# Gate logits one slot later, and low halves ahead of additions, at the end of image 2 of a metaformer block

## The edit

For image 2 alone, `adds_first` no longer holds in slots 18 to 22, so that there the low half of the next slot goes ahead of the addition, and `gate_logits(3)` moves from behind addition 22 to behind addition 23 and the normalisation that follows it. Images 0 and 1 keep their order.

```diff
 def adds_first(b, slot):
 
-    return b + 1 < B and (11 <= slot < (18 if b + 2 < B else SLOTS - 2) or b > 0 and slot in (1, 2))
+    return b + 1 < B and (11 <= slot < 18 or b > 0 and slot in (1, 2))
...
                 if b + 1 < B:
-                    if slot == 22:
+                    if slot == (22 if b + 2 < B else 23):
                         gate_logits(b + 1)
                     if slot == 23:
                         gate_ranks(b + 1)
```

## What the kernel has to compute

```python
x = x + _L0_conv_ref(_ln_c(x), ...)          # super-token attention
t = _to_tokens(x)
n = _ln_t(t)                                  # normalised over 96 channels
scores = n @ gate_w + gate_b                  # 4 gate logits for each token
probs = softmax(scores); mask = top-2 of probs
masked = probs * mask / sum(probs * mask)
h = gelu(n @ w1[e] + b1[e], approximate=False)   # 96 -> 384, each expert e
y = h @ w2[e] + b2[e]                            # 384 -> 96
t = t + sum over e of masked[e] * y[e]
```

## Baseline

| what | before |
|---|---|
| time, median of 3 | 469.71 us |
| span of the profiled execution | 467.6 us |
| TensorE matmul busy | 457.2 us (98%) |
| VectorE busy | 406.7 us (87%) |
| ScalarE busy | 340.1 us (73%) |
| GpSimd busy | 155.5 us (33%) |
| low half, L1112 | 91 times, mean 1773 ns |
| hidden values, L778 | 100 times, mean 1425 ns |
| granted TensorE clock | 1.000 |

### Profiler output for the unedited kernel

One profiled execution on the slowest core, in us unless ns is written; L12 is line 12 of the kernel. 1 busy time (PEld: TensorE's weight loads), 2 busy tenths in 40 slices (PEclk: granted clock), 3 DMA queues, 4 the chain that ended last, 5 costly groups with the idle time before them and its releaser, 6 DMA issues.

```text
span 467.6 us, 14037 instructions
## 1 busy us (share of the span) xinstructions
PE 457.2 (98%) x5742; PEld 330.4 (71%) x5742; DVE 406.7 (87%) x1094; ACT 340.1 (73%) x323; POOL 155.5 (33%) x297
## 2 busy tenths in 40 slices
PE   9899999999999999999999999999999999999996
PEld 5778766776777876776787876766666656666665
DVE  6687899879899989988899898978999888998886
ACT  1035348787978768778877768778978877999983
POOL 4153137530350882140360742140370840111100
PEclk9999999999999999999999999999999999999999
DMA  8749029053210246034200241025200322342100
GB/s 244 226 156 236 21 33 172 19 94 63 46 32 4 53 53 140 18 70 87 46 18 18 55 52 37 18 55 103 43 21 19 55 50 37 41 64 52 28 18 21
DMA packets 65324, 30.63 MB, mean 66 GB/s; under 512 B 63230, under 2 KB 63366, under 8 KB 64869
## 3 DMA queue, kind: packets, MB, share of 16 engines
q1 hardware_dynamic: 64146, 27.45, 28.7%
q10 hardware_dynamic: 1114, 2.29, 1.5%
HBM read 12.33 MB, written 4.82 MB: 37 GB/s over the span
## 4 chain that ended last, share of the span: by engine, by line
PE 70%; DVE 17%; ACT 5%; issue 4%; POOL 3%; DMA 1%; SPq 0%; DVEq 0%; ACTq 0%; POOLq 0%
PE ps L1451 20%; PE ps L1481 18%; PE ps L1486 8%; PE ps L1457 5%; DVE xt L1128 3%; PE ps L1309 3%; PE ps L1294 3%; DVE hl L1112 3%; PE ps L1271 3%; ACT h L778 3%; PE ps L1473 2%; PE ps L1389 2%; DMA xt<-xtok 1%; DVE xs L1023 1%; DVE st L997 1%
## 5 line engine op out<-in xcount | busy, mean ns | idle before, releaser
L778 ACT ACTIVATE h<-ps 128x1536 f32<-128x1536 f32 (+1 forms) x100 | 142.4, 1425 | 56.0 <-PE ps L1457 55.6
L1112 DVE TENSOR_TENSOR hl<-h,hh 128x1536 f16<-128x1536 f32 (+1 forms) x91 | 160.9, 1773 | 7.2 <-issue 6.9
L786 ACT CAST hh<-h 128x1536 f16<-128x1536 f32 (+1 forms) x91 | 133.3, 1465 | 2.9
L1128 DVE SCALAR_TENSOR_TENSOR xt<-ps,gl,xt 128x96 f32<-128x96 f32 (+1 forms) x400 | 99.8, 309 | 22.6 <-PE ps L1486 17.5
L548 POOL TENSOR_TENSOR x<-xs,x 128x384 f16<-128x384 f32 (+1 forms) x28 | 35.2, 1256 | 217.8 <-ACT x L743 217.8
L1481 PE MATMUL ps<-w_hi,hh 128*128 128x96 f16 x1092 | 104.5, 207 | 0.0
L1481 PE MATMUL ps<-w_lo,hh 128*128 128x96 f16 x1092 | 103.8, 206 | 0.0
L1481 PEld LDWEIGHTS ps<-w_hi,hh 128*128 128x128 f16 x1092 | 92.7, 98 | 11.0 <-issue 7.2
L1481 PEld LDWEIGHTS ps<-w_lo,hh 128*128 128x128 f16 x1092 | 94.1, 98 | 0.0
L1451 PE MATMUL ps<-xhl,w_b 128*128 128x512 f16 (+1 forms) x336 | 85.9, 352 | 0.0
L1451 PE MATMUL ps<-xhl,w_a 128*128 128x512 f16 (+1 forms) x336 | 85.7, 353 | 0.0
(11 more groups left out here) (169 smaller groups left out, 557.0 us busy)
## 6 DMA issues: line engine op xcount, KB each, us to landing
xch<-x SPq DMA_DIRECT2D x4, 1176.0 KB, 10.5
out<-xt SPq DMA_DIRECT2D x24, 192.0 KB, 2.3
xt<-xtok SPq DMA_DIRECT2D x4, 663.0 KB, 12.0
xt<-xtok SPq DMA_DIRECT2D x4, 612.0 KB, 9.3
h<-w ACTq DMA_DIRECT2D x2, 570.0 KB
h<-w ACTq DMA_DIRECT2D x1, 576.0 KB
xhl<-x SPq DMA_TRANSPOSE x28, 3.7
wqkv_sb<-wqkv ACTq DMA_DIRECT2D x1, 228.0 KB
```

Source lines behind the costliest of these rows:

```text
L778: act.activation(h32[:, i % 3, :, 0:width(i)], z, ACT.Gelu, scale=1.0 / WS).then_inc(S["h_ready"], 1)
L786: act.copy(hh[:, i % 3, :, 0:width(i)], h32[:, i % 3, :, 0:width(i)]).then_inc(S["hh_ready"], 1)
L1112: dve.tensor_tensor(hl[:, i % 2, :, 0:n], h32[:, i % 3, :, 0:n], hh[:, i % 3, :, 0:n], ALU.subtract).then_inc(S["hl_ready"], 1)
L1128: ins = dve.scalar_tensor_tensor(out=xt[0:n, b, t, 0:C], in0=ps[0:n, sum_bank(i), j * C:(j + 1) * C], scalar=gl[0:n, b % 2, t, e:e + 1], i ...
```

## A guess before measuring

The prediction took TensorE to be paced by VectorE in slots 18 to 24 of image 2. Its terms, -1.04, +1.93 and -0.72 us, left +0.17 us at addition 24: 469.8 us, no change, range 468.6 to 470.8.

## Measured

New time over old: 0.9984, so close to no change.

The changed kernel takes 468.99 us (468.19 to 469.57, 18 runs) against 469.62 us of the kernel before (469.28 to 470.69, 18 runs): ratio 0.9984, 95% interval 0.9977 to 0.9991. It is 0.63 us faster, little, but clear of the noise; no change was forecast. The span of the profiled execution falls from 467.6 to 467.0 us.

What follows compares the result with a forecast made beforehand.

Steps and rivals of the forecast that it cites:

- the logits' old length: Gate logits of image 3 on VectorE: 1.93 us ahead of addition 23, taken as 1.93 us ahead of addition 24.
- Its sum for the start of addition 24: VectorE, image 2: -1.04, +1.93 and -0.72 us were to make addition 24 start 0.17 us later.
- Low halves first: Slots 18 to 22 of image 2: spacing from about 3.43 to 3.25 us, giving back some 0.8 us in all.
- a stall at slot 19: TensorE, image 2: bias 19 moves from 361.36 to about 363.0, and slot 19 ends 1.4 us later.
- VectorE's wait before addition 24: VectorE, image 2: the 0.72 us of waiting ahead of addition 24 fill up, counted as -0.72 us.
- the way to a slower kernel that the prediction named: Gate exponentials over 2 us later, high halves of image 3's first slots slip behind them: 471.0 us, chance of slower 0.16.
- An expectation of no gain: Low halves first alone, slots 18 to 22 of image 2: addition 23 near 379.1 as before, 469.6 us, no change.

## Afterwards

### Why the prediction was wrong

In this part addition n is VectorE's addition of the products of slot n, and bias n is TensorE's bias product of slot n, which needs addition n-1. Slots are those of image 2 where nothing else is said.

**Outcome.** Forecast was no change, 469.8 us; measured was 468.99 us against 469.62 us, 0.63 us faster, inside the range of 468.6 to 470.8 but on the side that was not forecast.

**The main cause.** The gate logits of image 3 are four VectorE operations. In their old place, behind addition 22, the first two ran beside GpSimd's work on the low tokens of image 3, a subtraction (377.14 to 378.05) and a copy (378.12 to 378.52), and took 0.96 and 0.42 us. In the new place, behind addition 23, GpSimd is idle and they take 0.25 and 0.26 us. With the old order on VectorE and only the subtraction and the copy put behind the logits, the kernel takes 469.09 us against 469.85 us of the kernel before, 0.76 us less. The other way round, with the changed kernel's subtraction held back so that it starts with the moved logits, it stretches one of them to 0.91 us and the kernel takes 469.87 us: the whole gain is lost. The Trainium skill says in "SBUF — State Buffer", section "Who interferes with whom", that VectorE and GpSimd share a pair of SBUF ports, that a VectorE instruction with two SBUF inputs contends with a GpSimd instruction that reads SBUF, and that the one that comes second blocks until the other is through. The traces agree: the logits operation that began 0.07 us after the subtraction ended 0.12 us after it.

**The step that failed.** The prediction carried the logits' old length to their new place. Its sum for the start of addition 24 was: addition 23 comes 1.04 us earlier without the logits ahead of it, the logits' 1.93 us now stand ahead of addition 24, and a wait of 0.72 us there fills up, together 0.17 us later. The 1.93 us, from the first logits operation (377.21) to addition 23 (379.14), held 0.87 us of blocking, which is (0.96 - 0.25) + (0.42 - 0.26). In the new place it is 1.18 us from the first logits operation to the start of the ranks (379.98 to 381.16). With that term the sum is -1.04 + 1.18 - 0.72 = -0.58 us; addition 24 came at 382.77 instead of 383.40, 0.63 us earlier. The length of an operation was taken for its price without regard to what GpSimd did beside it.

**What held.** Low halves first do bring the low products of slots 19 and 20 to 3.25 us apart (364.31 to 367.56), and the switch does cost a stall at slot 19: the bias came at 363.01 where 363.0 was forecast, with a wait of 1.23 us. The low products of slot 23 came 0.61 us later (377.41 for 376.80) where 0.6 was forecast, and addition 23 started at 378.12 where 378.1 was. VectorE's wait before addition 24 filled up, also as forecast.

**What came after addition 24.** The first operation of the gate weights also ran beside a subtraction of GpSimd before (0.78 us) and not after (0.26 us), and addition 0 of image 3 came 0.98 us earlier (387.48 for 388.46). About 0.4 us of that went back: the exponentials run on ScalarE at 381.16 instead of 379.26, and ScalarE's high halves follow them. VectorE stands idle for 0.93 us before the low half of slot 2 of image 3 (389.39); the profile names no releaser, but the high half that it needs ends at 389.31. So bias 2 of image 3 gains only 0.60 us (392.11 for 392.71). That is the way to a slower kernel that the prediction named, late exponentials, but far too small to turn the sign.

**What the low halves first are worth.** With the logits moved alone the kernel takes 468.6 us, 1.25 us less than before and twice the gain of the full change; the two intervals overlap a little (ratios 0.9961 to 0.9983 and 0.9977 to 0.9991), while the traces put 0.56 us between them. From slot 17's addition to addition 24 the traces have 26.67 us before, 25.45 us with the logits moved alone and 26.00 us with the full change. So by the traces moving the logits gives 1.22 us there: 0.75 us by the shorter logits (1.18 for 1.93 us), and about 0.4 us because VectorE's waits ahead of addition 24, 0.47 us for GpSimd's deviation and 0.72 us, shrink to one of 0.78 us. In the full change the low halves first take 0.55 us back, by the stall at slot 19, of which the quicker slots make up only a part. The measured 0.63 us is the net of these, and that it lies close to the price of the blocking alone is in part chance. Without the move the low halves first gain: 469.1 us, 0.75 us less. An expectation of no gain failed there: it left out that the logits in their old place wait for the last result of GpSimd's deviation, and that this comes 0.59 us earlier when the last low half beside the deviation runs earlier (from 372.88 instead of 374.99). With the logits moved too, that path is idle: the result is there at 376.65 and the logits start at 379.98. That this wait is all of the gain with low halves alone is read from that run's trace; no further run isolates it.

### What to carry to other kernels

Before the duration of a VectorE or GpSimd operation is carried to another place, compare it with the same line elsewhere in the trace. The first logits operation runs once for each of the four images; where one of the four takes 0.96 us and the others 0.26 us, look for the neighbour on the other engine to which the rest belongs. Here a chain of small GpSimd operations, on which the logits waited, lost time to each of the four low halves that ran beside it, so moving a low half moved the end of the chain. Two changes that each gain need not add up: here one gained 1.25 us alone, the other 0.75 us, and both together 0.63 us.

### What the runs showed of the hardware that was not expected

The blocking stands inside the busy time of the blocked operation and not as idle time ahead of it, so neither the waits nor VectorE's 87% busy show it. A blocked VectorE operation ended 0.11 to 0.12 us after the GpSimd operation (378.17 after 378.05, 378.63 after 378.52, and with the subtraction held back to the moved logits 380.93 after 380.81). It works both ways: GpSimd's 17-element product (L586) took 1.85 us beside a low half that ran from 374.99 to 376.74, and 0.22 us without one. Which of these two began first the trace does not settle: it puts the start of the product at 374.97, 0.02 us ahead of the low half that held it up. A reduction on VectorE, which has one input, took 0.26 us beside GpSimd's copy (380.96 to 381.22, the copy from 380.87 to 381.27), as it did alone.
